# Gate and up products of the later expert slots in three rounded passes

### Which function is being tuned?

```python
for e in range(num_experts):
    mask = (max_ind == e)[:, None]
    h = jax.nn.silu(x @ gate_w[e]) * (x @ up_w[e])
    out = out + jnp.where(mask, h @ down_w[e], 0.0)
out = out * max_prob
```

### Which lines change?

From slot 6 (`SPLIT`) on, the gate and up products are computed as high x high + low x high + high x low, in rounded `fp32r` matmuls. For each of these slots ScalarE copies the slot's gate weights and up weights into a rounded buffer and VectorE subtracts to get the low part; both read the slot's place in the table themselves. The rows are split in the same way. The buffers of the attention's split weights and rows are used again, so no SBUF is added; those of the weights are single. The order of work on ScalarE in the loop changes as well: `x1_out` goes behind the two splits.

```diff
+        wx_hi, wx_lo = [w[:].rearrange("p c e -> p (c e)")[:, 0:GU] for w in (w_hi, w_lo)]
+        xs_hi, xs_lo = [[b[:, :, i * P:(i + 1) * P] for i in range(2)] for b in (xT, xT_low)]
...
+        SPLIT = FIRST
...
+        def weights_of(eng, value_load, s):
+            if s.known():
+                eng.wait_ge(sem("slot_w"), 1 if s.index() < EARLY else 2)
+            settle(eng)
+            return value_load(slot_w[0:1, bass.ds(s.index(), 1)], min_val=0, max_val=(E - 1) * EW)
...
-                nc.scalar.activation(xsT[s.half], SB[3][:, 0:D].rearrange("p (c t) -> p c t", c=KC), ACT.Copy).then_inc(sem("xsT"), 1)
+                to = xs_hi[s.half] if split(s) else xsT[s.half]
+                nc.scalar.activation(to, SB[3][:, 0:D].rearrange("p (c t) -> p c t", c=KC), ACT.Copy).then_inc(sem("xsT"), 1)
+
+            def g_high(s):
...
+                freed(act, "gate2_ps", s, back=1)
+                w = weights_of(act, nc.scalar.value_load, s)
+                nc.scalar.activation(wx_hi[:, 0:KC * F], w_exp[:, bass.ds(w, KC * F)], ACT.Copy).then_inc(sem("g_high"), 1)
+
+            def u_high(s):
+                freed(act, "up_ps", s, back=1)
+                w = weights_of(act, nc.scalar.value_load, s)
+                nc.scalar.activation(wx_hi[:, KC * F:GU], w_exp[:, bass.ds(w + KC * F, KC * F)], ACT.Copy).then_inc(sem("u_high"), 1)
...
-            expert_pipeline(act, [(hT_out, -1), (h_silu, 0), (x1_out, 0), (xsT_out, 1)])
+            expert_pipeline(act, [(g_high, 1), (hT_out, -1), (h_silu, 0), (xsT_out, 1), (u_high, 1), (x1_out, 0)])
...
+            def xs_low(s):
+                ready(dve, "xsT", s)
+                freed(dve, "up_ps", s)
+                nc.vector.tensor_tensor(xs_lo[s.half], SB[3][:, 0:D].rearrange("p (c t) -> p c t", c=KC),
+                                        xs_hi[s.half].bitcast(F32), ALU.subtract).then_inc(sem("xs_low"), 1)
+
+            def g_low(s):
+                ready(dve, "g_high", s, extra=-SPLIT)
+                w = weights_of(dve, nc.vector.value_load, s)
+                nc.vector.tensor_tensor(wx_lo[:, 0:KC * F], w_exp[:, bass.ds(w, KC * F)],
+                                        wx_hi[:, 0:KC * F].bitcast(F32), ALU.subtract).then_inc(sem("g_low"), 1)
+
+            def u_low(s):
...
-            expert_pipeline(dve, [(hidden, 0), (keep_few, 0), (combine, -1)])
+            expert_pipeline(dve, [(u_low, 0), (g_low, 1), (xs_low, 1), (hidden, 0), (keep_few, 0), (combine, -1)])
...
+            def split_passes(dst, s, cols, low_ready):
+
+                for c in range(KC):
+                    nc.tensor.matmul(dst, xs_hi[s.half][:, c, :], wx_hi[:, cols(c)], start=(c == 0), stop=False)
+                ready(pe, "xs_low", s, extra=-SPLIT)
+                for c in range(KC):
+                    nc.tensor.matmul(dst, xs_lo[s.half][:, c, :], wx_hi[:, cols(c)], start=False, stop=False)
+                low_ready()
+                for c in range(KC):
+                    ins = nc.tensor.matmul(dst, xs_hi[s.half][:, c, :], wx_lo[:, cols(c)], start=False, stop=(c == KC - 1))
+                return ins
+
             def xs_turn(s):
                 landed(pe, "xs_in", s)
                 freed(pe, "xsT", s, back=1)
+                if split(s) and not (s.known() and s.index() == SPLIT):
+                    ready(pe, "xs_low", s.later(-1), extra=-SPLIT)
...
+                if split(s):
+                    ready(pe, "g_high", s, extra=-SPLIT)
+                    split_passes(SB[0], s, lambda c: slice(c * F, (c + 1) * F),
+                                 lambda: ready(pe, "g_low", s, extra=-SPLIT)).then_inc(sem("gate2_ps"), 1)
+                    return
```

More of the change, by code:

```diff
@@ L233, in lightning_block, with split @@
         FIRST = EARLY + 1 + (EARLY + 1) % 2
+        SPLIT = FIRST
+        def split(s):
+            return not s.known() or s.index() >= SPLIT
+        def weights_of(eng, value_load, s):
[3 more added lines that the diff above has]
+            return value_load(slot_w[0:1, bass.ds(s.index(), 1)], min_val=0, max_val=(E - 1) * EW)
         assert (SLOTS - 1) % 2 == 0
@@ L619, in xsT_out @@
                 freed(act, "up_ps", s)
-                nc.scalar.activation(xsT[s.half], SB[3][:, 0:D].rearrange("p (c t) -> p c t", c=KC), ACT.Copy).then_inc(sem("xsT"), 1)
+                to = xs_hi[s.half] if split(s) else xsT[s.half]
+                nc.scalar.activation(to, SB[3][:, 0:D].rearrange("p (c t) -> p c t", c=KC), ACT.Copy).then_inc(sem("xsT"), 1)
+            def g_high(s):
+                if s.known() and s.index() == SPLIT:
+                    reached(act, "v_ps", 2 * NP)
+                    act.wait_ge(sem("w_exp"), 16 * 3 * E)
+                freed(act, "gate2_ps", s, back=1)
[5 more added lines that the diff above has]
+                nc.scalar.activation(wx_hi[:, KC * F:GU], w_exp[:, bass.ds(w + KC * F, KC * F)], ACT.Copy).then_inc(sem("u_high"), 1)
             def h_silu(s):
@@ L705, in _ @@
             h_silu(slot(5))
+            g_high(slot(6))
             x1_out(slot(5))
             xsT_out(slot(6))
-            expert_pipeline(act, [(hT_out, -1), (h_silu, 0), (x1_out, 0), (xsT_out, 1)])
+            u_high(slot(6))
+            expert_pipeline(act, [(g_high, 1), (hT_out, -1), (h_silu, 0), (xsT_out, 1), (u_high, 1), (x1_out, 0)])
         @block.vector
@@ L978, in keep_few @@
                 nc.vector.tensor_copy(tok_u[s.half][:], xs[s.half][:, TOK:ROW].bitcast(U32)).then_inc(sem("few"), 1)
+            def xs_low(s):
[9 more added lines that the diff above has]
+            def u_low(s):
+                ready(dve, "u_high", s, extra=-SPLIT)
+                w = weights_of(dve, nc.vector.value_load, s)
+                nc.vector.tensor_tensor(wx_lo[:, KC * F:GU], w_exp[:, bass.ds(w + KC * F, KC * F)],
+                                        wx_hi[:, KC * F:GU].bitcast(F32), ALU.subtract).then_inc(sem("u_low"), 1)
             def hidden(s):
@@ L1105, in _ @@
             combine(slot(3))
+            g_low(slot(6))
             hidden(slot(5))
+            xs_low(slot(6))
             keep_few(slot(5))
             combine(slot(4))
-            expert_pipeline(dve, [(hidden, 0), (keep_few, 0), (combine, -1)])
+            expert_pipeline(dve, [(u_low, 0), (g_low, 1), (xs_low, 1), (hidden, 0), (keep_few, 0), (combine, -1)])
         @block.tensor
@@ L1335, in gate2 @@
                 freed(pe, "sg", s, back=1)
-                w = weights_of(s)
+                if split(s):
[3 more added lines that the diff above has]
+                    return
+                w = weights_of(pe, nc.tensor.value_load, s)
                 for c in range(KC):
@@ L1343, in up2 @@
                 freed(pe, "hh", s, back=1)
-                w = weights_of(s)
+                if split(s):
+                    ready(pe, "u_high", s, extra=-SPLIT)
+                    split_passes(SB[1], s, lambda c: slice((KC + c) * F, (KC + c + 1) * F),
+                                 lambda: ready(pe, "u_low", s, extra=-SPLIT)).then_inc(sem("up_ps"), 1)
+                    return
+                w = weights_of(pe, nc.tensor.value_load, s)
                 for c in range(KC):
```

### What does the profiler show before the change?

The page is one execution under the profiler, slowest core; times in us unless marked ns, Lnnn a source line. Parts: engine busy times, 40 slices in busy tenths (PEclk is TensorE's granted clock), DMA queues, the critical chain, the costliest instruction groups (busy, mean ns, idle before and its releaser), DMA issues.

```text
span 301.1 us, 6531 instructions
## 1 busy us (share of the span) xinstructions
PE 273.8 (91%) x1986; PEld 195.8 (65%) x1987; DVE 148.7 (49%) x440; ACT 114.4 (38%) x265; POOL 82.6 (27%) x159
## 2 busy tenths in 40 slices
PE   1499999999999999988788999999999999999970
PEld 0297979888888979775555555655655565566540
DVE  2888477878787887867634512221221222122110
ACT  2674535445453535440324242224323432332220
POOL 5861203042323334151221621121112111211211
PEclk9999999999999999997899999999999999999998
DMA  6901503326160761510110441111111111111000
GB/s 167 326 19 24 191 0 126 123 91 192 50 235 9 266 220 38 208 43 36 39 51 9 134 154 36 36 52 43 36 39 36 32 36 41 53 31 42 28 0 0
DMA packets 18744, 24.78 MB, mean 82 GB/s; under 512 B 2783, under 2 KB 13440, under 8 KB 18720
## 3 DMA queue, kind: packets, MB, share of 16 engines
q1 hardware_dynamic: 15184, 18.91, 20.0%
q0 software_dynamic: 2144, 4.99, 4.8%
q10 hardware_dynamic: 1392, 0.57, 0.7%
HBM read 18.93 MB, written 6.45 MB: 84 GB/s over the span
## 4 chain that ended last, share of the span: by engine, by line
PE 77%; DVE 7%; issue 6%; DMA 2%; ACT 2%; POOL 2%; SPq 1%; DVEq 0%; POOLq 0%; ACTq 0%
PE S L1338 13%; PE S L1119 12%; PE OT L1364 12%; PE S L1346 11%; PE AO L1255 5%; PE S L1196 5%; PE OT L1219 4%; PE XT L1119 4%; DVE probs L792 4%; PE S L1354 3%; PE XT L1233 2%; PE S L1328 1%; PE XT L1130 1%; PE AO L1203 1%; DMA xin<-in_L_attn_x 1%
## 5 line engine op out<-in xcount | busy, mean ns | idle before, releaser
L454 POOL DMA_INDIRECT out<-kT,tok_u x23 | 22.7, 987 | 105.2 <-DVE kT L991 101.0
L984 DVE SCALAR_TENSOR_TENSOR probs<-S,vx,probs 128x512 f32<-128x512 f32 x23 | 17.3, 751 | 69.1 <-PE S L1346 69.1
L1338 PE MATMUL S<-w_exp,gT 128*128 x92 | 45.3, 615 | 2.8 <-issue 2.8
L1364 PE MATMUL OT<-w_exp,qb 128*128 x184 | 44.0, 382 | 2.2 <-ACT qb L637 1.6
L637 ACT ACTIVATE qb<-S 128x512 f32<-128x512 f32 x23 | 13.7, 597 | 82.0 <-PE S L1354 82.0
L1346 PE MATMUL S<-w_exp,gT 128*128 x92 | 44.0, 601 | 0.0
L792 DVE TENSOR_TENSOR probs<-S,decay 128x1024 f32<-128x1024 f32 x32 | 37.7, 1219 | 4.0 <-PE S L1196 3.6
L1364 PEld LDWEIGHTS OT<-w_exp,qb 128*128 128x128 f32 x184 | 33.2, 190 | 7.5 <-issue 3.8
L1338 PEld LDWEIGHTS S<-w_exp,gT 128*128 128x128 f32 x92 | 15.9, 191 | 17.7 <-issue 16.4
L1346 PEld LDWEIGHTS S<-w_exp,gT 128*128 128x128 f32 x92 | 16.3, 195 | 12.5 <-issue 12.4
L991 DVE SCALAR_TENSOR_TENSOR kT<-OT,few,xn 128x256 f32<-128x256 f32 x23 | 11.1, 484 | 24.3 <-PE OT L1364 24.3
(11 more groups left out here) (202 smaller groups left out, 476.5 us busy)
## 6 DMA issues: line engine op xcount, KB each, us to landing
w_exp<-in_L_ffn_gate_w SPq DMA_DIRECT2D x8, 512.0 KB, 3.7
w_exp<-in_L_ffn_up_w SPq DMA_DIRECT2D x8, 512.0 KB, 5.6
w_exp<-in_L_ffn_down_w SPq DMA_DIRECT2D x8, 512.0 KB, 7.1
vx<-sorted_rows SPq DMA_DIRECT2D x23, 134.0 KB, 2.1
xin<-in_L_attn_x SPq DMA_DIRECT2D x8, 256.0 KB, 2.9
sorted_rows<-pad_row POOLq DMA_DIRECT2D x5, 134.0 KB, 2.5
sorted_rows<-pad_row SPq DMA_DIRECT2D x4, 134.0 KB, 2.7
out<-kT,tok_u POOLq DMA_INDIRECT x23, 2.4
```

What stands on the lines that cost most here:

```text
L454: pool.indirect_dma_start(out=out_rows, out_offset=bass.IndirectOffsetOnAxis(ap=tok_u[s.half][:, 0:1], axis=0), in_=yo[s.half], in_offset= ...
L984: nc.vector.scalar_tensor_tensor(out=hh[s.half], in0=SB[1], scalar=xs[s.half][:, ROOT:ROOT + 1], in1=sg[s.half], op0=ALU.mult, op1=ALU.mul ...
L1338: ins = nc.tensor.matmul(SB[0], xsT[s.half][:, c, :], w_exp[:, bass.ds(w + c * F, F)], start=(c == 0), stop=(c == KC - 1))
L1364: ins = nc.tensor.matmul(OT[:, 0:D], hT[s.half][:, c, :], w_exp[:, bass.ds(w + GU + c * D, D)], start=(c == 0), stop=(c == FC - 1))
```

### What were the times without the change?

| | before |
|---|---|
| median of 3 runs | 301.72 us |
| the profiled execution, its time | 302.74 us |
| its span in the trace | 301.1 us |
| TensorE busy over the span | 273.8 us (91%) |
| VectorE, ScalarE busy over the span | 148.7 us (49%), 114.4 us (38%) |
| from 195 to 285 us: TensorE busy | 90.00 of 90.00 us, granted clock 1.00 |
| from 195 to 285 us: VectorE, ScalarE busy | 20.96 us, 29.32 us |
| a slot's rows, from issue of the load to landing, median | 2.1 us |

### What did the forecast say?

TensorE was taken to bound the loop at 5.9 us a slot; replacing 3.42 us with 2.6 to 2.9 us gives 5.1, with waits 5.25. Saving 0.63 us over 17 slots, 10.7 us, gives 291 us, range 286.5 to 296.5.

### Did it help?

The edit cost 5.2% of the run time.

The change makes the kernel slower: 317.92 us median (315.98 to 318.61, 4 runs) against 302.05 us for the kernel before beside it; the ratio is 1.0517 (95% interval 1.047 to 1.0564). The profiled execution took 317.65 us with a span of 316.0 us, 14.9 us more than before.

The account below looks back on a forecast made before the run.

Parts of the forecast that it names:

- the cost of loads and handoffs: Splits in the loop: ScalarE carries 4.3 us a slot, VectorE 4.4 us, before new register loads; both still fit, barely.
- the sentence on how it might end slower: Register loads and handoffs lengthen the next rows' load ring through ScalarE and VectorE to 6.1 us a slot, 305 us; slower 0.06.
- The wait that was seen but sized wrong: Transposed hidden rows leave ScalarE behind the gate's copy, about 2.0 us after the gate product, just when down wants them.
- The gain that was counted on: Gate and up products in the loop: TensorE alone would come down from 5.9 to 5.1 us a slot.
- the added products: Two times six rounded products of 512 columns, at most 0.24 us each, likelier 0.215 us: 2.6 to 2.9 us a slot.

### Why was the prediction wrong?

The forecast was 291 us, faster with a chance of 0.91. The time was 317.92 us against 302.05 us.

**The main cause.** For every split slot three engines load the slot's place in the expert weights into a register, and in the program the load stands behind a semaphore wait. So it begins only when what is waited for has happened, and the work begins after it. In the changed kernel ScalarE began its copy 0.79 us after the gate product had ended (246.16 to 246.95), VectorE its subtraction 0.94 us after ScalarE's copy (248.01 to 248.95), and TensorE the down product 1.04 us after the hidden rows were there. Two of these gaps, ScalarE's and TensorE's, lie on one ring with the weights' copy, the hidden rows' copy, down and the next gate product, and that ring is 6.76 us long, where the slot had taken 5.885 us. With the loads written ahead of the waits, and nothing else altered, the kernel took 301.5 us: the 15.9 us of loss are gone. With down's load alone moved it took 308.38 us, with those of the splits alone 306.77 us; the gains of 9.5 and 11.2 us overlap, and together they are 16.4 us.

**The step that failed: the cost of loads and handoffs.** The forecast added up ScalarE's and VectorE's work in a slot "before their new register loads", found 4.3 and 4.4 us, said that both still fit, and put the slot at 5.25 us; it took 6.77 us. The work was right: copies of 1.06 us against an estimate of 1.04, subtractions of 1.23 us as read, and a slot's records in the changed kernel add up to about 4.3 and 4.4 us. What failed is that the loads were left out of the sum, with no reason given: the 0.79 us on ScalarE and the 1.04 us on TensorE, of which the loads are the greater part, stand on the ring that sets the slot. They were named only in the sentence on how it might end slower, with 305 us; the mechanism there was near, but it was thought to run through the next rows' load, and it ran through the hidden rows' copy and down. Slower as a whole was given a chance of 0.06, and the 6.1 us a slot of that sentence was still too short by 0.67 us.

**The wait that was seen but sized wrong.** The forecast had the hidden rows leave ScalarE at about 2.0 us after the gate product, just when down wants them. They left at 2.33 us (246.16 to 248.49), and down needed another 1.04 us for its own load. This load is in the kernel before too, and there TensorE does not wait for it. In its timeline the hidden rows' copy ends at 251.29 us (250.69 and 0.60), and the next down is

```profile
252.43 1.89 PE L1364 MATMUL OT<-w_exp,qb 128*128 x8
```

so down begins 1.14 us later, and TensorE was busy with the up product and the rows' transposition until then. A load of 1.04 us, as in the changed kernel, fits into that with some 0.1 us to spare, by this estimate. The runs bear it out: with the weights' splits left out of the loop (slot 6's split weights used for all later slots), and so with shorter gate and up products and nothing else new in TensorE's way, TensorE stood idle 0.15 to 0.43 us before each down. The order on ScalarE was not the matter by itself: with only the hidden rows' copy put ahead of the weights' copy, the kernel took 313.6 us, because the splits, the row buffer and the load of the next rows then came later.

The Trainium skill, in "Advanced Engine Details and Errata", section "Sequencer Loop", says that a control instruction starts executing in microcode, and that other engine instructions can be read and queued while it does. What the traces show fits this: in the kernel before, TensorE lost no time to down's load while it had earlier products to run, and in the changed kernel 0.79 to 1.04 us passed where the engine had nothing left to run when the wait ended.

**The gain that was counted on.** TensorE's work was forecast at 5.1 us a slot, 0.78 us below before. With the weights' splits left out of the loop and down's load moved, a slot took 5.47 us (295.53 us in all), 0.42 us below. TensorE was still idle for 0.11 us a slot before down there, so its own work is about 5.36 us, an estimate from these two numbers, and a third of the forecast gain was not there. The term that was too small is the one of the added products. The sum went with the low end of its 2.6 to 2.9 us; measured from start to start the rounded gate and up products take 3.06 us, where the plain ones took 3.48 us (means from 196 to 282 us). A pair of rounded products steps by 0.46 us, so 0.23 us each, where 0.215 was thought likelier than the bound of 0.24, and the first pair of each product takes 0.54 to 0.66 us until the second, which the forecast did not have. Of the gain that was there, the three passes alone, with the weights' splits left out of the loop and down's load where it was, brought only 0.17 us a slot (300.53 us), because down's load became the limit: moving it as well gave the 295.53 us.

The splits with all loads moved cost 0.37 us a slot on top (5.84 against 5.47 us). From start to start, 0.25 us of it lies between the rows' transposition and down and 0.11 us around the third pass of up. Both fit one cause, VectorE's subtraction for the up weights, which comes behind the combination of the last slot's output and for which the third pass, and down's load behind it, have to wait. No run tested this.

The Trainium skill, in "FP8 and Floating Point Precision", section "TensorE Precision Notes", gives true float32 four passes through the array. The trace agrees roughly: a plain product of 512 columns steps by 0.86 us and a rounded one by 0.23 us, a ratio of 3.7. By an estimate from the page's four passes, with one for a rounded product, three rounded passes would save a quarter; measured from start to start it was 12% (3.48 to 3.06 us), and the measurement decides.

**What was right.** TensorE bounds the loop of the kernel before, three rounded passes take less of its time than plain float32, and the splits leave ScalarE and VectorE with time over. None of this decided the outcome.

### What carries over to other kernels?

Before moving work onto an idle engine inside a tight loop, count each handoff, not the busy time alone: follow the ring from the end of one product to the same point of the next step, and add what stands in each engine's program between the wait and the work. Write address and register loads ahead of the wait, and then look in which earlier wait of that engine's order they have ended up. And where an engine is full, look for what its fullness hides: here down's load, of 1.0 to 1.1 us, was just covered, and the three passes, with the weights' splits left out, brought 0.17 us a slot before it was moved and 0.42 us after.

### What did the runs show of the hardware?

With the load of a run-time address between them, 0.79 us on ScalarE, 0.94 to 1.12 us on VectorE and 1.03 to 1.08 us on TensorE passed from the end of a wait to the first work, in a slot of under 7 us; in ScalarE's stream the load itself shows as rows of 0.27 and 0.15 us with gaps around them. With the load ahead of the wait the same handoffs took 0.12 us (gate product to ScalarE's copy) and 0.14 us (ScalarE's copy to the subtraction); for TensorE's down no run shows the handoff alone. A pair of rounded products of 512 columns stepped by 0.46 us at a granted clock of 1.00, but the first pair of each product by 0.54 to 0.66 us; two plain float32 products of that size took 1.72 us.
